# Row maxima of attention scores in units of two groups, split on GpSimd

### What is the reference?

```python
q = _apply_rope(q)
k = _apply_rope(k)
k = jnp.repeat(k, GROUP, axis=1)
v = jnp.repeat(v, GROUP, axis=1)
scores = jnp.einsum('bhqd,bhkd->bhqk', q, k)
causal = jnp.triu(jnp.ones((t, t), dtype=bool), k=1)
scores = jnp.where(causal, -jnp.inf, scores)
attn = jax.nn.softmax(scores / jnp.sqrt(jnp.float32(HD)), axis=-1)
ctx = jnp.einsum('bhqk,bhkd->bhqd', attn, v)
...
x = _layernorm(x + _L0_attn_ref(x, L0_attn_Wq, L0_attn_Wk, L0_attn_Wv, L0_attn_Wo), axis=-1)
```

### What does the change do?

- The maxima of two groups, not four, are split, transposed, copied and sent at once (`UG`, `UH`): 16 units in place of 8 halves. Unit u is made in group 2(u - 1), ahead of the groups 2u and 2u + 1 that use it.
- Four groups of score tiles, 48 tiles, run ahead of group 0; groups 0 to 27 hold 12 each and groups 28 to 31 none. Six banks of PSUM serve the first 36 tiles, not 48; three of the matmuls without use are gone.
- From unit 1 on, the five steps of the split are on GpSimd, after the first mask of an even group. Those of unit 0 stay on VectorE, each between two row maxima.
- The transposes write into the second half of the second S^T tile in PSUM (`S2P[1]`), not into `MIS`, and stand on TensorE ahead of the first S^T tile of the next group; the second S^T tile of the next group waits for ScalarE's copy. Their wait for the normalisation of the group before is gone.
- Some routing and layernorm steps of the second and third sequence on VectorE, which stood between the groups 26 and 27, are now laid beside score tiles.

```diff
+UG = 2
+UNITS_S1 = NB * G // UG
+UH = UG * GH
+LEAD = 2 * UG
+SIX = 3 * S1_TILES
-LEAD = HG + 1
...
 def s1_before(s):
-    return min(S1_ALL, S1_TILES * LEAD + (S1_TILES * 3 // 2 * s if s < 2 else S1_TILES * (s + 1)))
+    return min(S1_ALL, S1_TILES * (LEAD + s))
...
-        MRP = MIS[:, T // 2:T].bitcast(BF16)
+        MRP = S2P[1][:, 1, 0:T // 2].bitcast(BF16)
...
             maxima_out(0)
             load_stacks(sp, 3)
+            maxima_out(1)
             for b in range(2, NB):
                 for c in range(PARTS):
                     k_out(b, c)
             q_out(3, 2)
             q_out(4, 3)
-            maxima_out(1)
...
+            maxima_out(2)
+            maxima_out(3)
             next_stacks(4)
-            maxima_out(2)
             w13_in(0)
+            maxima_out(4)
+            maxima_out(5)
             next_stacks(5)
...
+            def split_maxima(u):
+                nm = NM[:, :, u * UH % H:u * UH % H + UH]
+                ns = NS[:, u % 2, :, :, :]
+                pool.wait_ge(s1_free, S1_TILES * UG * (u + 1) + 6)
+                pool.wait_ge(ns_ready, u)
+                if u >= 2:
+                    pool.wait_ge(mrT_ready, u - 1)
+                n = 4 * (u - 1)
+                nc.gpsimd.tensor_copy(ns[:, :, 0, :], nm).then_inc(split_step, 1)
+                pool.wait_ge(split_step, n + 1)
+                nc.gpsimd.tensor_tensor(NR[:, 0, :, :], nm, ns[:, :, 0, :], ALU.subtract).then_inc(split_step, 1)
...
+                nc.gpsimd.tensor_copy(ns[:, :, 2, :], NR[:, 1, :, :]).then_inc(ns_ready, 1)
...
                                             pattern=[[0, GH], [1, P]], channel_multiplier=-1).then_inc(sel_done, 1)
+                    if kt == 0 and s % UG == 0 and s < NB * G - UG:
+                        split_maxima(s // UG + 1)
...
                     exps(s, k)
-                    if k == (3 if s < S1_LAST else 5) and s % HG == 2 and s < NB * G - HG:
-                        maxima_rows((s + 2) // HG)
+                    if k == 4 and s % UG == 0 and s < NB * G - UG:
+                        maxima_rows(s // UG + 1)
...
                 def ahead(k):
                     if s + 1 < NB * G:
-                        if k == 0 and s % HG == HG - 1:
-                            rows_here((s + 1) // HG)
+                        if k == 0 and s % UG == UG - 1:
+                            rows_here((s + 1) // UG)
+                        if k == 1 and next_unit is not None:
+                            pe.wait_ge(mr_ready, next_unit + 1)
                         s2_tile(s + 1, k)
...
                     fill(3)
-                    if max_half is not None:
-                        maxima(max_half, s)
...
                     fill(5)
+                    if next_unit is not None:
+                        maxima(next_unit)
                     ahead(0)
...
-            for i in range(S1_TILES * HG + 2):
+            for i in range(SIX + 1):
                 s1_tile(i)
                 keep_warm(WARM[i % S1_TILES])
-            for i in range(3):
-                keep_warm(8 * G * HD)
+            pe.wait_ge(s1_free, SIX + 6)
             maxima(0)
-            for i in range(S1_TILES * HG + 2, S1_TILES * LEAD):
+            for i in range(SIX + 1, S1_TILES * LEAD):
                 s1_tile(i)
                 keep_warm(WARM[i % S1_TILES])
+            pe.wait_ge(mr_ready, 1)
             rows_here(0)
...
-                if s % HG == 2 and s < NB * G - HG:
-                    half = (s + 2) // HG
-                    split_maxima(half, 0)
-                    split_maxima(half, 1)
-                    for i in range(t0, min(t0 + 1, t1)):
-                        s1_max(i)
-                    split_maxima(half, 2)
-                    split_maxima(half, 3)
...
-                if s == NB * G - 6:
-                    for k in range(17, 21):
-                        choose(1, k)
-                    for k in range(4):
-                        weigh(1, k)
-                if s == NB * G - 5:
-                    normalise(2)
-                    place(1, MIS)
```

More of the change, by code:

```diff
@@ L163, in program @@
         NM = sb("NM", [P, QT, H])
-        NR = sb("NR", [P, 2, QT, H // 2])
-        NS = sb("NS", [P, 2, QT, PARTS, H // 2], BF16)
-        MR = sb("MR", [PARTS * H // 2, 2, T], BF16)
+        NR = sb("NR", [P, 2, QT, UH])
+        NS = sb("NS", [P, 2, QT, PARTS, UH], BF16)
+        MR = sb("MR", [PARTS * UH, 2, T], BF16)
         IDF = sb("IDF", [P, P])
@@ L271, in program @@
         dve_step = sem("dve_step")
-        ns_ready = sem("ns_ready"); mrT_ready = sem("mrT_ready"); mr_ready = sem("mr_ready")
-        mrow = [sem(f"mrow{i}") for i in range(4)]
+        split_step = sem("split_step"); ns_ready = sem("ns_ready"); mrT_ready = sem("mrT_ready"); mr_ready = sem("mr_ready")
+        mrow = [sem(f"mrow{i}") for i in range(SLOTS // UG)]
         sel_done = sem("sel_done")
@@ L363, in _, with maxima_out @@
             load_stacks(sp, 2)
-            def maxima_out(half):
-                sp.wait_ge(mr_ready, half + 1)
-                s0 = half % 4 * HG
+            def maxima_out(u):
+                sp.wait_ge(mr_ready, u + 1)
+                s0 = u * UG % SLOTS
                 for a in range(PARTS):
-                    sp.dma_start(qs[ROWS + a:ROWS + a + 1, s0:s0 + HG, :, :].rearrange(
-                        "p s h t -> p (s h) t"), MR[a * H // 2:(a + 1) * H // 2, half % 2, :]).then_inc(
-                            mrow[half % 4], 16)
+                    sp.dma_start(qs[ROWS + a:ROWS + a + 1, s0:s0 + UG, :, :].rearrange(
+                        "p s h t -> p (s h) t"), MR[a * UH:(a + 1) * UH, u % 2, :]).then_inc(
+                            mrow[u % (SLOTS // UG)], 16)
             def next_stacks(half):
@@ L399, in _ @@
                 sp.wait_ge(k_done[b], 2 * SCR)
+            maxima_out(2)
+            maxima_out(3)
             next_stacks(4)
-            maxima_out(2)
             w13_in(0)
+            maxima_out(4)
+            maxima_out(5)
             next_stacks(5)
-            maxima_out(3)
             w13_in(1)
+            maxima_out(6)
+            maxima_out(7)
             next_stacks(6)
-            maxima_out(4)
+            maxima_out(8)
+            maxima_out(9)
             sp.wait_ge(pad_ready, 1)
@@ L414, in _ @@
             next_stacks(7)
-            maxima_out(5)
-            maxima_out(6)
+            for u in range(10, 13):
+                maxima_out(u)
             sp.wait_ge(s2_ready, S2_TILES * 3 * G)
@@ L420, in _ @@
             sp.dma_start(w2s_sb[0:CW[2], 2, :], ws2[2 * P:2 * I, :]).then_inc(ld_w2, 16)
-            maxima_out(7)
+            for u in range(13, UNITS_S1):
+                maxima_out(u)
             def shared_out(b):
@@ L563, in deviation @@
                 nc.gpsimd.tensor_tensor(RSTD[:, ts], RSTD[:, ts], SHIFT[:, ts], ALU.mult).then_inc(rstd_ready, 1)
+            def split_maxima(u):
[9 more added lines that the diff above has]
+                nc.gpsimd.tensor_tensor(NR[:, 0, :, :], nm, ns[:, :, 0, :], ALU.subtract).then_inc(split_step, 1)
+                pool.wait_ge(split_step, n + 2)
+                nc.gpsimd.tensor_copy(ns[:, :, 1, :], NR[:, 0, :, :]).then_inc(split_step, 1)
+                pool.wait_ge(split_step, n + 3)
+                nc.gpsimd.tensor_tensor(NR[:, 1, :, :], NR[:, 0, :, :], ns[:, :, 1, :], ALU.subtract).then_inc(
+                    split_step, 1)
+                pool.wait_ge(split_step, n + 4)
+                nc.gpsimd.tensor_copy(ns[:, :, 2, :], NR[:, 1, :, :]).then_inc(ns_ready, 1)
             pool.wait_ge(vc_init, 2)
@@ L632, in mid, with maxima_rows @@
                         mid_ready, 1)
[L634 to L638, removed]
+            def maxima_rows(u):
+                act.wait_ge(mrT_ready, u + 1)
+                if u >= 2:
+                    act.wait_ge(mrow[(u - 2) % (SLOTS // UG)], 48 * ((u - 2) // (SLOTS // UG) + 1))
+                nc.scalar.activation(MR[:, u % 2, :], MRP[0:PARTS * UH, :], ACT.Copy).then_inc(mr_ready, 1)
             hi(0)
@@ L842, in stacks_here, with rows_here @@
                 pe.wait_ge(stack[half % 4], 64 * (half // 4 + 1))
-            def rows_here(half):
-                pe.wait_ge(mrow[half % 4], 48 * (half // 4 + 1))
+            def rows_here(u):
+                pe.wait_ge(mrow[u % (SLOTS // UG)], 48 * (u // (SLOTS // UG) + 1))
             def s1_tile(i):
@@ L855, in s1_tile @@
                     stacks_here(s // HG)
-                banks = S1P6 if i < S1_TILES * HG else S1P
+                banks = S1P6 if i < SIX else S1P
                 slot = s % SLOTS
@@ L901, in group @@
                 t0, tn = s1_before(s), s1_before(s + 1) - s1_before(s)
-                max_half = (s + 2) // HG if s % HG == 2 and s < NB * G - HG else None
+                next_unit = s // UG + 1 if s % UG == 0 and s < NB * G - UG else None
                 def fill(k):
@@ L980, in group @@
                 pe.wait_ge(norm_done, s + 1)
```

(46 more changed lines are left out.)

### What does the profiler show before the change?

One profiled execution on the slowest core, in us unless ns is written; L12 is line 12 of the kernel. 1 busy time (PEld: TensorE's weight loads), 2 busy tenths in 40 slices (PEclk: granted clock), 3 DMA queues, 4 the chain that ended last, 5 costly groups with the idle time before them and its releaser, 6 DMA issues.

```text
span 695.7 us, 13336 instructions
## 1 busy us (share of the span) xinstructions
PE 642.1 (92%) x4150; PEld 395.3 (57%) x4150; DVE 442.3 (64%) x1207; ACT 284.7 (41%) x488; POOL 348.9 (50%) x480
## 2 busy tenths in 40 slices
PE   8999899999999999999999889999999999999920
PEld 5586334444445444444343577877777777777710
DVE  3399788877887889777845448235555555555515
ACT  2422446564665555654666331112222222222215
POOL 6495223332332323444555477734666666656645
PEclk9999999999999999999998999999999999999975
DMA  6575708070441800007200033664666766676668
GB/s 221 138 175 123 211 3 223 2 256 20 182 96 35 198 2 5 9 28 168 70 28 17 26 113 112 222 207 88 110 110 109 112 110 110 102 118 110 94 125 276
DMA packets 53091, 77.65 MB, mean 112 GB/s; under 512 B 6235, under 2 KB 47875, under 8 KB 52107
## 3 DMA queue, kind: packets, MB, share of 16 engines
q1 hardware_dynamic: 37747, 56.08, 28.7%
q0 software_dynamic: 14448, 19.31, 17.1%
q10 hardware_dynamic: 832, 1.44, 0.6%
HBM read 42.68 MB, written 33.74 MB: 110 GB/s over the span
## 4 chain that ended last, share of the span: by engine, by line
PE 77%; DVE 13%; DMA 5%; issue 2%; ACT 2%; POOL 1%; SPq 0%; ACTq 0%; DVEq 0%; POOLq 0%
PE S2P L1156 12%; PE PVP L894 11%; PE S1P L864 10%; PE S1P L1169 9%; PE S2P L885 9%; DVE NM L1259 7%; PE S2P L1094 5%; PE S1P L867 3%; PE S1P L1113 3%; DMA acc<-ATT,QS 3%; PE MIS L994 2%; PE S2P L1102 2%; PE MIS L1018 2%; DMA XT<-in_xT 1%; PE PVP L1148 1%
## 5 line engine op out<-in xcount | busy, mean ns | idle before, releaser
L1259 DVE TENSOR_REDUCE NM<-S1P 128x1 f32<-128x384 f32 (+2 forms) x352 | 203.5, 597 | 63.5 <-PE S1P L867 58.5
L682 ACT ACTIVATE ATT<-S2P 128x1024 f32<-128x1024 f32 (+1 forms) x192 | 163.6, 880 | 78.5 <-PE S2P L885 76.4
L594 POOL DMA_INDIRECT acc<-ATT,QS x79 | 122.9, 1556 | 87.6 <-DVE ATT L1605 71.8
L864 PE MATMUL S1P<-KS,QS 72*128 72x256 bf16 (+1 forms) x472 | 123.7, 305 | 5.8 <-DVE NM L1259 5.0
L572 POOL COPY VC<-VA 128x8 f32<-128x8 f32 x128 | 24.7, 193 | 200.7 <-ACT ATT L682 200.0
L1156 PE MATMUL S2P<-W,ATT 128*128 x316 | 106.5, 459 | 0.8 <-DVE ATT L1590 0.8
L885 PE MATMUL S2P<-QS,KS 75*128 75x512 bf16 (+1 forms) x352 | 101.2, 366 | 2.0 <-ACT ATT L682 1.9
L864 PEld LDWEIGHTS S1P<-KS,QS 72*128 72x128 bf16 x472 | 42.1, 98 | 95.9 <-DVE NM L1259 74.1
L894 PE MATMUL PVP<-ATT,VC 128*32 128x512 f32 (+3 forms) x1024 | 96.5, 453 | 0.1
L867 PE MATMUL S1P<-MQ,IDB 128*128 128x128 bf16 (+1 forms) x352 | 84.7, 241 | 0.0
L575 POOL TENSOR_SCALAR_AFFINE_SELECT ATT<-ATT 128x512 f32<-128x512 f32 x128 | 81.5, 637 | 0.0
(11 more groups left out here) (225 smaller groups left out, 799.4 us busy)
## 6 DMA issues: line engine op xcount, KB each, us to landing
QS<-expert_rows SPq DMA_DIRECT2D x79, 136.5 KB, 2.5
QS<-q_parts SPq DMA_DIRECT2D x21, 384.0 KB
W<-in_w SPq DMA_DIRECT2D x2, 3168.0 KB, 13.0
W<-acc SPq DMA_DIRECT2D x16, 256.0 KB, 5.6
q_parts<-W SPq DMA_DIRECT2D x12, 256.0 KB, 6.1
QS<-in_w SPq DMA_DIRECT2D x1, 2816.0 KB
expert_rows<-PADX SPq DMA_DIRECT2D x17, 136.5 KB, 2.4
k_parts<-W SPq DMA_DIRECT2D x24, 96.0 KB, 7.3
```

The costliest lines, as they stand in the source:

```text
L594: nc.gpsimd.indirect_dma_start(acc[n % 2], bass.IndirectOffsetOnAxis(XS[n % BUFS][:, D:D + 1].bitcast(U32), 0), YS[n % 4], None, compute_o ...
L682: nc.scalar.activation(dst, src, ACT.Exp, scale=SCALE).then_inc(exp_done, 1)
L864: nc.tensor.matmul(dst[:, h, :], qs[0:ROWS, slot, h0 + h, q * P:(q + 1) * P], KS[0:ROWS, slot, 0:w], start=(h == 0), stop=True, skip_group ...
L1259: nc.vector.tensor_reduce(NM[:, q, s % G * GH + h0:s % G * GH + h0 + nh], banks[i % len(banks)][:, 0:nh * w].rearrange("p (h k) -> p h k", ...
```

### How fast was the old version?

| what | before |
| --- | --- |
| device time, median of 3 (lowest, highest) | 698.08 us (696.2, 704.05) |
| the profiled execution: its own time | 697.5 us |
| the profiled execution: span on the core | 695.7 us |
| PE (TensorE matmul) busy | 642.1 us, 92% |
| DVE (VectorE) busy | 442.3 us, 64% |
| ACT (ScalarE) busy | 284.7 us, 41% |
| POOL (GpSimd) busy | 348.9 us, 50% |
| chain that ended last, share of PE | 77% |
| chain that ended last, share of DVE | 13% |
| row maxima, `s1_max`, 352 instructions on DVE | 203.5 us |

### What was predicted before the run?

TensorE was taken as the bound where the change acts. The terms, 9.5 + 4 - 6.5 + 8 - 12, gave 3 us of gain, raised to 4.5 for copy time hidden behind fillers: 693.5 us, from 686 to 701.

### What happened to the run time?

Run time went up by 0.75%.

The change makes the kernel slower: 702.35 us (median of 20 executions) against 696.71 us (20 of the kernel before), a ratio of 1.0075 with a 95% interval of 1.0047 to 1.0102. The profiled execution took 705.48 us, its span is 703.7 us; it lies in the upper part of the changed kernel's executions (698 to 707 us but for one), so the two traces differ by 8.0 us where the medians differ by 5.6 us. Medians in this text are over all executions of a kernel, while the ratios leave out those that are over 1.5% above the kernel's fastest: one of 20 here, and further down four of ten with matmuls added (709 to 718 us) and three of ten with GpSimd's rotation moved (700 to 706 us).

A forecast was written before the change was run, and what follows sets the result against it.

The forecast's parts named there:

- six score tiles fewer in groups 0 and 1: Groups 0 and 1: each loses six score tiles, group 1 shrinking from 14.00 to about 9 us; gain about 9.5 us.
- an earlier first S^T matmul: Ahead of group 0: it waits for twelve score tiles fewer, but then for the row maxima's copy on ScalarE; gain about 4 us.
- more fillers in groups 26 and 27: Groups 26 and 27: from 6.00 and 6.70 us without fillers to about 9.6 us each; loss 6.5 us.
- splits that leave VectorE: Seven groups with VectorE splits lose their extra of about 1 us over an ordinary group; gain 8 us.
- fifteen sets of transposes and copies: Fifteen groups: four transposes and a ScalarE copy ahead of the last exponential, 0.8 us a group; loss 12 us.
- The strongest way to the other side: Fifteen groups: ScalarE's wait for transposes and GpSimd splits cost 1.5 us each, time about 704 us; slower given 0.10.

### Why was the prediction wrong?

The prediction was 693.5 us, 4.5 us faster, from four terms: six score tiles fewer in groups 0 and 1, an earlier first S^T matmul, more fillers in groups 26 and 27, and splits that leave VectorE against fifteen sets of transposes and copies. The kernel became slower, 702.35 us against 696.71. The main cause is two waits on TensorE that the change brings with it, of 3.06 and 1.56 us, with the stretches at the half clock that can follow them; neither the waits nor the clock stood in the sum. With the causes of both taken away (a load of 3.2 MB moved behind the last rows of maxima, and GpSimd's last rotation moved behind the first split) the kernel took 691.6 us, 0.9931 of the kernel before (0.9880 to 0.9982), where the changed kernel took 1.0075 of it.

- The first wait is ahead of group 0. The prediction put the first S^T matmul 4 us earlier, since twelve score tiles fewer stand ahead of it, and looked for the limit in the order on ScalarE. This step failed: it came 3.4 us later, at 71.87 us, and ScalarE was idle for 1.30 us ahead of its copy, waiting for TensorE. The split of the first unit is now done twelve microseconds earlier, at 47 to 56 us, where GpSimd rotates the last projection; a subtraction on VectorE took 4.03 us and ended with GpSimd's multiplication. TensorE waited 3.06 us for banks, the granted clock went to 0.50, the 1.2 GHz level, and stayed there until about 79.5 us. With the rotation started after the split (and ScalarE's copy put ahead of the parts that now come later), the subtraction took 0.18 us, the first S^T matmul came at 63.72 us, 4.8 us earlier than in the kernel before, which is about the predicted 4 us, and group 0 ended 10.4 us earlier than in the changed kernel. What the clock adds to the wait shows in two other traces with the subtraction as slow: with matmuls without use in the wait, the clock stayed at 1.00 and group 0 ended 5.2 us earlier; with nothing edited here, but 13.6 us at the half clock where the changed kernel had 27.3, it ended 4.46 us earlier. The Trainium skill's page "GPSIMD Engine Reference", section "Key points", says that GpSimd shares its SBUF interfaces with VectorE, with contention for instructions that have two SBUF inputs or run in a 2-port mode. The trace agrees for the subtraction, which reads two SBUF tensors (4.03 against 0.18 us); row maxima, which read PSUM, took 0.69 us beside GpSimd and without it.
- The second wait is in group 25. The prediction had no term for it. The kernel sends rows of maxima every two groups now, so those of groups 26 and 27 are sent 12 us after the issue of the second expert weights, 2816 KB of them in one load, and not 32 us as before. TensorE waited 1.56 us for them, until 12 us after their issue, where rows had landed within 2.1 to 2.4 us in the kernel before. The clock ran at 0.50 for 13.7 us, and groups 25 and 26 took 14.17 and 12.06 us. With only the load moved behind the last rows, they took 9.21 and 9.35 us, and the kernel 695.41 us, 0.9979 of the kernel before (0.9946 to 1.0012). The Trainium skill's page "DMA: Bandwidth & Descriptors", section "Queues, rings and completion order", says that each DMA engine takes the descriptors of one queue row in order; the trace agrees, as TensorE had to wait for small transfers issued behind the load until some 24 us after the load's issue. No run separates this from a bandwidth that the transfers share.
- Six score tiles fewer in each of groups 0 and 1, said to be worth 9.5 us: about 2 us too much. Group 1 went from 13.76 to 8.96 us, but the 14.00 us that the prediction took for it held 3.4 us at the half clock, which are no score tiles. Group 0, from its first S^T matmul to its end, took 15.18 us before and 12.65 us with the rotation moved, at a clock of 1.00 both times; that makes 7.3 us for the two. With the rotation moved both groups together with the stretch ahead of them ended 12.1 us earlier than in the kernel before (85.33 against 97.44 us); the prediction had 13.5 us for that.
- Fillers in groups 26 and 27, said to cost 6.5 us: the right size, in part by luck. With the load moved, groups 26 and 27 took 19.52 us against 14.36 before, 5.2 us more, and group 28, which the prediction left out, 1.4 us more. The prediction had started from 6.00 and 6.70 us, shorter than the two groups were (7.06 and 7.30 us).
- The transposes and copies in fifteen groups, said to cost 0.8 us each, 12 us: too much. A group with them takes 9.36 us and one without 8.96, so 0.40 us, which is the time of the four transposes; ScalarE's copy and the five steps on GpSimd cost nothing there. Groups 2 to 24 gained 4.63 us together, where this term, with the 8 us for the splits that leave VectorE, came to a loss of 4 us. An estimated 1.6 us of the gain is a half clock of 3.4 us in groups 13 and 14 that the kernel before had in its trace and the changed kernel had not; one as long cost 1.56 us there in the kernel with the load moved.
- The strongest way to the other side, 704 us, was given to ScalarE and GpSimd delaying these fifteen groups by 1.5 us each. The time came out near it, but not by this way.

What stays open is when the clock falls, and for how long: a wait of 1.56 us in group 25 was followed by the half clock in one trace, one of 2.09 us at the same place in another trace was not, and the same 3.06 us were followed by 27.3 us of it in one trace and 13.6 in another. A single trace therefore can gain or lose some 5 us at a place that was not edited, which is a part of why the two gains, 6.9 and 8.3 us by medians, came to 10.8 us together; the rest is not shown. The spread of the changed kernel's executions goes with the clock: those of 705 to 707 us have a mean granted clock of 0.945 to 0.951, those of 698 to 700 us one of 0.959 to 0.962. At which places it fell in each is known only for the one that was profiled.

### What carries over to other kernels?

When a chain is cut into smaller units, each transfer moves to another time: for every small transfer that the bound engine will wait for, list the large loads that are issued shortly ahead of it in the same queue, and put these behind the last small one. Before moving VectorE operations with two SBUF inputs, look at what GpSimd runs at the new time. And on TensorE the price of a wait is not its length: two waits of 3.06 and 1.56 us were followed by stretches at the half clock that cost more than the waits themselves.

### What had not been expected of the hardware

- A VectorE subtraction of 128x32 took 4.03 us beside two GpSimd multiplications of 128x1024 and 0.18 us without them; a row maximum of 128x512 from PSUM took 0.69 us in both cases.
- TensorE waited for three transfers of 8 KB each, issued 12 us behind a load of 2816 KB, until about 12 us after their issue; transfers of 16 KB in the kernel before landed within 2.1 to 2.4 us.
- Added work need not cost: with matmuls without use in a wait on TensorE, group 0 ended 5.2 us earlier in the trace, at a clock of 1.00. Whether such matmuls pay in the kernel's time is not shown.
- The same program up to group 0, with the same wait of 3.06 us, had 27.3 us at the half clock in one execution and 13.6 us in another, and group 0 ended 4.46 us apart.
